# A three-layer graph network: the rows of 24 gathers leave SyncE, and twelve gathers a layer are issued ahead of the last block

## The diff under test

SyncE reads no rows any more: all 391 pairs of a layer are gathered by GpSimd. The rows of the new `x` are also stored a second time, without block 0, to `y1` and `y2`, whose last row is zero. In layers two and three the first six pairs (`AHEAD`, twelve tiles) are gathered from there: an edge whose source is in block 0 gets the zero row (`idx2`). These gathers wait for the stores of the 48 other blocks, not for that of block 0. A 0/1 matrix (`hot`) of 128 nodes by 128 edges is made for each of the twelve tiles from the node numbers, in columns of `acc` whose blocks are closed; once block 0's rows are there, TensorE multiplies it by them (`first_block`) and VectorE adds the product to the gathered rows (`first_rows`). The last two pairs' sums are added earlier and in another order, with the last pair's two tiles in two banks, and the stores of blocks and the loads of `x` are issued some steps earlier.

```diff
@@ -84,19 +83,20 @@
     XR, SR, TR, AR = 12, 8, 3, 6
     XB, XT, TB = 4, 2, 4
     PAD = 1000000
-    BY_ROW = (((117, 207, 297, 387), (117, 207, 297, 387), (117, 207, 297, 387)),
-              ((), (), ()))
-    LISTS = (24, 34)
     BR = 196
     HW = 12
     HIGH = -4096
 
     x1 = nc.dram_tensor("x1", (N, D), F32).ap()
     x2 = nc.dram_tensor("x2", (N, D), F32).ap()
+    y1 = nc.dram_tensor("y1", (N - 127, D), F32).ap()
+    y2 = nc.dram_tensor("y2", (N - 127, D), F32).ap()
     attr_t = nc.dram_tensor("attr_t", (NG, 64, 512), F32).ap()
     HR = 128 * R * NB
     sums = nc.dram_tensor("sums", (HR + 128, D), F32).ap()
     xs = [x_in, x1, x2, out]
+    others = [None, y1, y2]
+    AHEAD = 6
 
     order, _, _, blocks, starts, first = plan()
...
@@ -149,7 +149,9 @@
         bad = sb("bad", [128, 2])
         flag = sb("flag", [1, 1], I32)
         mask = sb("mask", [128, 1], I32)
-        zcol = sb("zcol", [128, 1])
+        zcol = sb("zcol", [128, 2])
+        idx2 = sb("idx2", [128, 2, 2 * AHEAD], I32)
+        node = sb("node", [128, 1])
         ones = sb("ones", [128, 1])
         eps = sb("eps", [128, 1])
...
@@ -241,51 +244,6 @@
 
             return head_tile(order[n // 4]) + n % 4
 
-        def by_row(l, q):
-
-            for f in range(2):
-                if q in BY_ROW[f][l]:
-                    return f, BY_ROW[f][l].index(q)
-            return None
-
-        pairs = [(l, q) for l in range(L) for q in range(NP) if by_row(l, q) is None]
-        place_of = {p: i for i, p in enumerate(pairs)}
-        starts_row = [384 * (NB - 1), 384 * (NB - 2)]
-        row_buf = [acc[:, :, a:a + D] for a in starts_row]
-        row_list = [acc[:, :, a:a + D].bitcast(I32) for a in starts_row]
-        row_pack = [acc[:, :, a + D:a + D + 128].bitcast(U16) for a in starts_row]
-        row_words = [acc[:, :, a + D:a + D + 128].bitcast(I32) for a in starts_row]
-
-        def rows_of(l, q):
-
-            if by_row(l, q):
-                return row_buf[by_row(l, q)[0]]
-            a = 2 * place_of[l, q] % XR
-            return xg[:, a:a + 2, :]
...
@@ -308,7 +266,7 @@
         def mix_step(l, k, m):
 
             if m == 0 and k == NB - 1:
-                return NP - 2
+                return NP - 1
             return starts[k] + (2 * m if wide(l, k) else 1 + m)
 
         def products(k, m):
@@ -316,15 +274,39 @@
             b = pD[m // 2] if k < NB - 1 else (pT, pT, pE[0], pE[1])[m]
             return b[0:rows(k), 256 * (m % 2):256 * (m % 2) + 256]
 
+        def sums_bank(l, q, i):
+
+            V = l * NP + q
+            return pA[(V + (i if q == NP - 1 else 0)) % 2]
+
         def acc_by(k):
 
             return min(NT, 2 * (starts[k] - 2))
 
+        def twice(K, i):
+
+            return sum(n % NB < NB - 1 for n in range(i, min(K, NB * (L - 1)), TB))
+
+        hosts = [16, 12]
+        assert blocks[0:2] != hosts and all(2 * reach[b] > 40 for b in hosts)
+        hosts_k = [blocks.index(b) for b in hosts]
+        assert max(starts[k] for k in hosts_k) + 6 < 366
+
+        def hot(j):
+
+            b, h, c = hosts[j // 6], j // 3 % 2, 128 * (j % 3)
+            return acc[:, h, 384 * b + c:384 * b + c + 128]
+
+        def hot_group(i):
+
+            b, h = hosts[i // 2], i % 2
+            return acc[:, h, 384 * b:384 * b + 384]
+
         def slot(l, j):
 
             return 4 * ((l * NQ + j // 4) % (SR // 4)) + j % 4
 
-        end = starts[-1] + 20
+        end = starts[-1] + 16
 
 
 
@@ -604,35 +586,25 @@
                 else:
                     eng.wait_ge(s_no, k + 1)
                 eng.dma_start(xs[l + 1][128 * blocks[k]:128 * blocks[k] + n, :], t[0:n, K % TB, :]).then_inc(s_xo[K % TB], 16)
+                if l < L - 1 and k < NB - 1:
+                    a = 128 * (blocks[k] - 1)
+                    eng.dma_start(others[l + 1][a:a + n, :], t[0:n, K % TB, :]).then_inc(s_yo[K % TB], 16)
 
             for g in range(3):
                 load_attr(g)
 
-            def load_lists(f, l):
-                eng.wait_ge(s_d1, NB * l + f + 1)
-                for i, q in enumerate(BY_ROW[f][l]):
-                    for h in range(2):
-                        p, b, c = list_spot(i, h)
-                        a = 128 * tile(2 * q + h)
-                        eng.dma_start(row_list[f][p:p + 1, b, 128 * c:128 * c + 128],
-                                      src[a:a + 128].rearrange("(q p) -> q p", q=1)).then_inc(s_sr[f], 16)
-
-            numbers = []
-
-            def load_rows(l, i, r0, r1):
-                if r0 == 0 and i == 0:
-                    eng.wait_ge(s_pk[0], 2 * l + 2)
-                elif r0 == 0:
-                    eng.wait_ge(s_sc, l * NT + 2 * (BY_ROW[0][l][i - 1] + 1))
-                for r in range(r0, r1):
-                    if r % 16 == 0:
-                        numbers[:] = load_numbers(0, SP, i, r)
-                    eng.dma_start(row_buf[0][r % 128:r % 128 + 1, r // 128, :],
-                                  xs[l][bass.ds(numbers[r % 16], 1), :]).then_inc(s_row[0][l], 16)
+            def load_sources(l):
+                for k in hosts_k:
+                    eng.wait_ge(s_d1, NB * l + k + 1)
+                for j in range(2 * AHEAD):
+                    a = 128 * tile(j)
+                    n = min(128, E - a)
+                    eng.dma_start(hot(j)[:, 0:n].bitcast(I32), src[a:a + n].rearrange("(q p) -> q p", q=1)
+                                  .broadcast_to([128, n])).then_inc(s_br0, 16)
 
             def fast():
                 for l in range(L):
-                    late = (15, 12, 17)[l]
+                    late = (13, 9, 15)[l]
                     for q in range(-4, end):
                         if l == 0 and q % 2 == 0:
...
@@ -653,15 +625,12 @@
                                 load_x0(1)
                         if q == 8 and l:
                             load_weights(l)
-                        for f in range(2):
-                            if q == LISTS[f] and BY_ROW[f][l]:
-                                load_lists(f, l)
-                        if row_range(0, l, q):
-                            load_rows(l, *row_range(0, l, q))
-                        for k in starting(q, 11 if l else 14):
+                        if q == 370 and l < L - 1:
+                            load_sources(l)
+                        for k in starting(q, 8 if l else 12):
                             if k + XB < NB:
                                 load_x(l, k + XB)
-                        for k in starting(q, 11):
+                        for k in starting(q, 9):
                             if l == L - 1 and k + 2 < NB:
                                 load_x0(k + 2)
@@ -689,37 +658,43 @@
             eng.memset(ones[:, :], 1.0).then_inc(s_cst, 1)
             eng.memset(mask[:, :], HIGH).then_inc(s_cst, 1)
             eng.memset(eps[:, :], 1e-5).then_inc(s_cst, 1)
+            eng.iota(node[:, :], [[0, 1]], base=0, channel_multiplier=1,
+                     allow_small_or_imprecise_dtypes=True).then_inc(s_nd, 1)
             eng.memset(diff[:, :], 0.0).then_inc(s_df, 1)
             for i, (fill, b) in enumerate(((0.5, 0), (-0.5, 1), (0.5, -127))):
                 eng.wait_ge(s_df, i + 1)
                 eng.affine_select(out=diff[:, :], in_=diff[:, :], compare_op=ALU.not_equal, fill=fill,
                                   base=b, pattern=[[-1, 128]], channel_multiplier=1).then_inc(s_df, 1)
 
-            def gather(l, q, i):
-                P = place_of[l, q]
-                n = 2 * P + i
-                if P >= XR // 2 and i == 0:
-                    before, pair = pairs[P - XR // 2]
-                    eng.wait_ge(s_sc, before * NT + 2 * (pair + 1))
-                c = tile(2 * q + i)
+            def gather(l, j):
+                n = l * NT + j
+                if n >= XR:
+                    eng.wait_ge(s_sc, 2 * ((n - XR) // 2 + 1))
+                if l and j < 2 * AHEAD:
+                    rows_in, rows_at = others[l], idx2[:, 1, j:j + 1]
+                else:
+                    rows_in, rows_at = xs[l], idx[:, tile(j):tile(j) + 1]
                 eng.indirect_dma_start(
-                    out=xg[:, n % XR, :], out_offset=None, in_=xs[l],
-                    in_offset=bass.IndirectOffsetOnAxis(ap=idx[:, c:c + 1], axis=0)).then_inc(s_g[n % XR], 16)
+                    out=xg[:, n % XR, :], out_offset=None, in_=rows_in,
+                    in_offset=bass.IndirectOffsetOnAxis(ap=rows_at, axis=0)).then_inc(s_g[n % XR], 16)
 
             eng.wait_ge(s_src, 16)
-            for l, q in pairs[0:XR // 2]:
-                gather(l, q, 0)
-                gather(l, q, 1)
+            for j in range(XR):
+                gather(0, j)
 
             def fast():
                 for l in range(L):
                     if l:
+                        eng.wait_ge(s_zr, 32)
+                        eng.wait_ge(s_i2, 6)
+                        for i in range(TB):
```

(168 more changed lines are left out.)

## What the kernel has to compute

```python
ew = edge_attr @ edge_w + edge_b                      # 100000 x 32 @ 32 x 256
inv_cnt[i] = 1 / max(segment_sum(edge_type == i, dst), 1)
for l in range(3):
    msg = relu(x[src] * ew)
    out = 0
    for i in range(3):                                # the relation of an edge
        h = segment_sum(msg * (edge_type == i), dst)
        out += (h * inv_cnt[i]) @ weights[l, i]
    x = x + relu(out + x @ roots[l] + biases[l])
result = layernorm(x_in + x)
```

## The kernel as it stood

| what | value |
|---|---|
| time, median of 3 runs | 2970.11 us (2967.33 to 2970.14) |
| the profiled execution's own time | 2972.65 us |
| its span | 2970.9 us |
| PE (TensorE) busy | 2606.8 us (88%) |
| DVE (VectorE) busy | 2132.5 us (72%) |
| ACT (ScalarE) busy | 1279.9 us (43%) |
| POOL (GpSimd) busy | 2203.1 us (74%) |
| gathers (L705) | 774 from the input, 1548 from `x1` and `x2`, 947 to 950 ns each |
| idle of POOL ahead of those 1548 | 502.6 us |
| start of the last gather of the kernel | 2953.3 us |
| last store of a block of layer one, of layer two, issued | 1003.47 us, 1983.2 us |

### Profiler output for the unedited kernel

The page is one execution under the profiler, slowest core; times in us unless marked ns, Lnnn a source line. Parts: engine busy times, 40 slices in busy tenths (PEclk is TensorE's granted clock), DMA queues, the critical chain, the costliest instruction groups (busy, mean ns, idle before and its releaser), DMA issues.

```text
span 2970.9 us, 70558 instructions
## 1 busy us (share of the span) xinstructions
PE 2606.8 (88%) x18388; PEld 2393.3 (81%) x18388; DVE 2132.5 (72%) x5995; ACT 1279.9 (43%) x2735; POOL 2203.1 (74%) x2339
## 2 busy tenths in 40 slices
PE   7999999998999788888888888878889888888887
PEld 6888888988989677777787887767778878787877
DVE  6777777877778566666676676656767777777776
ACT  6667776776766322333333333322323323323232
POOL 7777777777777577777777777767777777777775
PEclk9999999999999899999999999988999999999999
DMA  6555656555555445455454544545555555555554
GB/s 171 157 160 159 163 160 161 160 158 158 153 160 159 141 141 147 145 148 148 148 148 147 150 147 148 148 129 156 151 151 158 151 155 155 157 151 158 153 154 122
DMA packets 322184, 452.10 MB, mean 152 GB/s; under 512 B 158839, under 2 KB 209526, under 8 KB 321782
## 3 DMA queue, kind: packets, MB, share of 16 engines
q0 software_dynamic: 111456, 304.50, 36.0%
q1 hardware_dynamic: 209796, 142.86, 16.7%
q10 hardware_dynamic: 530, 0.18, 0.0%
HBM read 402.47 MB, written 44.82 MB: 151 GB/s over the span
## 4 chain that ended last, share of the span: by engine, by line
PE 39%; POOL 22%; DMA 16%; issue 13%; SPq 5%; DVE 3%; ACT 1%; DVEq 0%; POOLq 0%
POOL xg L705 22%; PE bank L890 19%; DMA xg<-x,idx 12%; PE bank L942 9%; PE bank L872 8%; SPq L630 3%; DMA xg<-in_x_dram,idx 2%; PE bank L848 2%; DVE acc L1048 1%; DVE xg L1196 1%; DMA hs<-in_edge_attr_dram 1%; SPq L283 1%; SPq L580 1%; SPq L574 0%; PE bank L915 0%
## 5 line engine op out<-in xcount | busy, mean ns | idle before, releaser
L705 POOL DMA_INDIRECT xg<-x,idx x1548 | 1465.5, 947 | 502.6 <-issue 365.7
L890 PE MATMUL bank<-S,xg 128*128 128x96 f32 x9288 | 1309.1, 286 | 140.4 <-DVE acc L1048 97.8
L791 ACT ACTIVATE xg<-xg 128x512 f32<-128x512 f32 x1161 | 731.1, 630 | 1567.8 <-DVE xg L1196 1558.6
L890 PEld LDWEIGHTS bank<-S,xg 128*128 128x128 f32 x9288 | 1169.6, 197 | 222.6 <-ACT xg L791 195.5
L1196 DVE TENSOR_TENSOR xg<-xg,bank 128x512 f32<-128x512 f32 x1161 | 796.9, 686 | 698.5 <-issue 342.6
L872 PE MATMUL bank<-wsb,at 128*128 128x256 f32 x4692 | 910.1, 317 | 145.4 <-DVE xg L1196 120.2
L705 POOL DMA_INDIRECT xg<-in_x_dram,idx x774 | 735.3, 950 | 247.2 <-issue 201.7
L872 PEld LDWEIGHTS bank<-wsb,at 128*128 128x128 f32 x4692 | 682.9, 196 | 228.1 <-issue 97.0
L1048 DVE TENSOR_TENSOR acc<-acc,bank 128x192 f32 x2346 | 814.5, 347 | 42.5 <-PE bank L890 22.1
L942 PE MATMUL bank<-W,acc 128*128 128x256 f32 (+1 forms) x1764 | 495.4, 404 | 3.1 <-DVE acc L1048 3.1
L942 PEld LDWEIGHTS bank<-W,acc 128*128 128x128 f32 (+1 forms) x1764 | 379.9, 255 | 4.9 <-DVE acc L1048 3.5
(11 more groups left out here) (69 smaller groups left out, 756.7 us busy)
## 6 DMA issues: line engine op xcount, KB each, us to landing
at<-attr_t SPq DMA_DIRECT2D x390, 128.0 KB
acc<-x SPq DMA_DIRECT2D x2048, 1.0 KB
attr_t<-at SPq DMA_DIRECT2D x195, 128.0 KB
xg<-x,idx POOLq DMA_INDIRECT x1548
acc<-in_x_dram SPq DMA_DIRECT2D x1024, 1.0 KB
hs<-in_edge_attr_dram SPq DMA_DIRECT2D x194, 64.0 KB
xg<-in_x_dram,idx POOLq DMA_INDIRECT x774
x<-t SPq DMA_DIRECT2D x96, 128.0 KB
```

Of the source, the lines that this page charges most:

```text
L705: eng.indirect_dma_start(out=xg[:, n % XR, :], out_offset=None, in_=xs[l], in_offset=bass.IndirectOffsetOnAxis(ap=idx[:, c:c + 1], axis=0) ...
L791: eng.activation(v, v, ACT.Relu).then_inc(s_r, 1)
L890: last = eng.matmul(pA[V % 2][:, 192 * i + 96 * h:192 * i + 96 * h + 96], rows_of(l, q)[:, i, 128 * h:128 * h + 128], S[:, slot(l, 2 * q + ...
```

## A guess before measuring

GpSimd was taken to set the pace wherever it gathers: 2970.1 + 30 - 23.5 - 4 - 1 = 2971.6 us. Predicted 2972 us, 8 times in 10 between 2961 and 2983.

## Timing with the edit

About level: a run takes 0.39% more time than it did.

The changed kernel takes 2982.76 us (median of 8 runs, 2980.61 to 2986.32), the kernel before 2971.54 us (2967.33 to 2977.61) beside it: 11.2 us more, ratio 1.0039 (95% interval 1.0029 to 1.005). The profiled execution took 2983.37 us, its span is 2981.6 us.

What follows compares the result with a forecast made beforehand.

Steps and rivals of the forecast that it cites:

- The pace of GpSimd: GpSimd paces wherever it gathers; 24 more gathers there at 1.25 us each cost +30 us.
- pair 0 is collected about 18 us after the last gather of the old layer: At each layer border, the thirteenth gather waits for this collection, so 3 to 5 us stay idle.
- the borders shrink from 31.5 to 8 us: GpSimd's idle time at the two layer borders, partly filled by twelve early gathers each: a gain of 23.5 us.
- The forecast's terms: 2970.1 + 30 (gathers) - 23.5 (borders) - 4 (SyncE's rows) - 1 (end) = 2971.6 us.
- The rival, product and addition: First six pairs after a border run at 3.5 us, not 2.5; GpSimd held 5 us more per border: about 2982 us.
- The slower side: The outcome that the changed kernel is slower, chance 0.34; its strongest way was put at about 2982 us.
- The rows in layer one: VectorE waited 4.31 us for rows by SyncE there; with SyncE free, some 4 us come back.
- The end: The shorter last steps of a layer save about 1 us at the end.

## Review

### Why the prediction was wrong

The forecast was 2971.6 us, no change; measured were 2982.76 us, 0.39% slower.

**The main cause.** At each of the two layer borders of the changed kernel the loads of the first edge attributes of a new layer are issued only behind the last block's store, and the first six pairs, gathered early, can't leave the ring without them. TensorE waited 5.60 and 4.91 us for them at the two borders. With these loads alone issued ahead of the store, the kernel was 3.0 us slower than the kernel before and no longer 11.2 us. So 8.3 of the 11.2 us hang on this wait (with what it cost TensorE behind it), and GpSimd's idle time at the borders fell from 15.10 to 7.31 us.

**The pace of GpSimd: right.** The forecast took every gather at 1.25 us and 24 more gathers for +30 us. The pace in the middle of layer two is the same after, 201 gathers in 250 us. With 24 more gathers on GpSimd and none early, the kernel was 23.2 us slower. In that run's profile the borders had given back 6.7 us and layer one 5.9, which leaves 17.4 of the 30, and its span was 18.1 us longer. What is left is small: the gathers' own durations were some 1.0 us longer in layer two and 1.7 us in layer three of the changed kernel than the count explains.

**The step that failed: pair 0 is collected about 18 us after the last gather of the old layer.** The thirteenth gather, which waits for that, began 23.1 us after the end of the old layer's last gather at the first border (991.66 to 1014.74) and 22.3 us at the second (1978.47 to 2000.72). The forecast had listed what pair 0 waits for: the last block's rows, the products, an addition, a multiplication, a ReLU. It left out the edge attributes, without which TensorE can't make pair 0's edge weights. The timeline before has that wait too (start, duration, instruction, idle before and releaser):

```profile
1004.03 1.75 SPq L586 DMA_DIRECT2D at<-attr_t  x3
...
1006.49 2.08 PE L872 MATMUL bank<-wsb,at 128*128 128x256 f32 x8 [4.10 <-DMA at<-attr_t]
...
1012.62 0.69 DVE L1196 TENSOR_TENSOR xg<-xg,bank 128x512 f32<-128x512 f32 x1 [9.18 <-DMA xg<-x,idx]
```

There nobody felt it: TensorE waited 4.10 us for the attributes and had still made the edge weights long before the first gathered rows came, at 1012.62 us. The change removed the later of two waits and put the earlier one on the path.

It also made that wait longer. From the issue of the loads to TensorE's first product with them it was 2.5 us at both borders before (1004.03 to 1006.49 us) and 2.5 to 2.7 us in the other kernels without early gathers; in the changed kernel it was 4.0 and 3.45 us, and 4.0 and 4.2 us when it ran without product and addition. The early gathers were in flight then. With the 4.10 us that TensorE waited before, the extra 1.5 us makes the 5.60.

With the loads moved ahead of the store, the distances were 18.3 and 19.1 us, near the forecast's 18, in an execution whose last block's products took 1.6 and 1.8 us longer than the changed kernel's.

**What that did to the sum.** The forecast let the borders shrink from 31.5 to 8 us; they shrank to 15.1. So 16.4 us came back and not 23.5. The forecast's terms add up to 1.5 us over the kernel before and 11.2 were measured: 7.1 of the 9.7 us between them are this term.

**The rival, product and addition: real, but the smaller part.** The slower side had been laid to the extra product and addition of the first six pairs, at 3.5 us a pair. They ran at 1.6 to 2.6 us a pair (the products began at 1007.90, 1010.46, 1012.04, 1014.28, 1016.51 and 1018.75 us), and behind the thirteenth gather the ring never held GpSimd up by more than the usual 0.3 us. Leaving both out brought 3.3 us and left the wait for the attributes at 5.58 and 5.70 us. That this rival's 2982 us is so near the time measured is luck.

**The rows in layer one: right in size, with the wrong wait named.** The forecast was that layer one gets 4 us back when no pair waits for SyncE's rows. Its last gather ended 5.45 us later with eight gathers more, so 10 - 5.45 = 4.55 us came back. The wait that the forecast quoted, 4.31 us of VectorE at 988.62 us, lies behind the layer's last gather and lengthened the border; what layer one's gathers had lost was the 5.07 us that GpSimd stood still at 770.97 us, behind VectorE's wait of 3.39 us for SyncE's rows of pair 297. With the rows left out in layer one alone, eight gathers more cost 2.6 us in the whole kernel (interval -0.6 to 5 us), and the first border shrank from 19.27 to 12.15 us.

**The end: not shown.** From the end of the last gather to the end of the span it was 16.6 us before and 15.5 after, 1.1 us less, and 1 was forecast. But it was 18.7 us in another execution with the end of the kernel before, and 15.2 to 18.3 us in three with the end of the changed kernel, so one pair of profiles can't show a microsecond.

**What stays open.** With the attributes early, the borders still had 3.28 and 4.03 us of idle time; product and addition stand between block 0's rows and pair 0's collection, and in the profiled execution the last block's products ran at a lower clock at both borders. The two fixes together weren't tried. The loads of attributes took longer in both profiles in which TensorE waited for them with early gathers in flight; that they did so because they share the DMA engines was not tested.

### What to carry to other kernels

When a change starts the work behind a barrier earlier, list everything that the first item after the barrier needs, also what arrived in time before. The next wait can stand in the trace already, on an engine that isn't on the path: here it was TensorE's 4.10 us for the attributes. And a load that is issued among early gathers may take longer than it did alone, as here 4.0 us and not 2.5. Loads that don't depend on the barrier's result belong ahead of the instruction that waits for it in the issuing queue. Before work is moved off a slow helper queue or onto a saturated engine, price both sides: here a pair by SyncE saved GpSimd 2.5 us, but in layer one about three quarters of that went in waits for its rows (four pairs given back to GpSimd cost 2.6 us and not 10, with an interval of -0.6 to 5 us).

### What the runs showed of the hardware

A wait at a border can cost TensorE more than its length. In the changed kernel TensorE was busy 0.27 of the 5 us from 1001 to 1006 us, and the granted clock in the 6 us behind that was 0.59 of full speed, that is mostly the lower of its two levels (1.2 and 2.4 GHz); with the attributes loaded early, and TensorE busy 4.26 of those 5 us, it was 1.00. Windows view (stretch and its length, then busy time and instructions of PE, PEld, DVE, ACT and POOL, granted clock, DMA share, GB/s), first of the changed kernel, then of the run with the attributes early:

```profile
1001.00:1006.00 5.00, 0.27 (x2) 0.00 (x0) 0.91 (x2) 0.84 (x1) 3.78 (x5) 0.81 0.66 173
1006.00:1012.00 6.00, 5.12 (x20) 4.52 (x21) 1.97 (x4) 0.62 (x1) 0.88 (x1) 0.59 0.69 161
```

```profile
1001.00:1006.00 5.00, 4.26 (x13) 3.31 (x13) 1.86 (x6) 0.79 (x1) 3.78 (x5) 0.70 0.36 105
1006.00:1012.00 6.00, 5.65 (x37) 5.01 (x38) 4.43 (x8) 1.32 (x3) 2.54 (x3) 1.00 0.56 163
```

The first four products of the layer took 1.22 us and not 0.71, the product with block 0's rows 1.91 and not 1.02: another 1.4 us on top of the 5.60. The Trainium skill ("TensorE: Matmul & The Clock Gate", "What's actually happening") says that the throttled state is the default and that activity releases it. These rows agree: 0.59 behind the idle stretch, 1.00 behind the busy one.

Not every such wait had this price at once. In the run with no pair ahead TensorE waited 4.33 us for the same loads and was busy 0.49 of the 4.80 us from 999 to 1003.8 us. The clock was still 1.00 in that stretch, and the first eight products took 1.32 us; in the kernel before, eight products behind a wait of 4.10 us took 2.08 us. With no pair ahead the clock fell later, to 0.50 from 1005 to 1013 us:

```profile
999.00:1003.80 4.80, 0.49 (x3) 0.15 (x1) 1.13 (x3) 0.84 (x1) 0.74 (x1) 1.00 0.30 89
...
1005.00:1013.00 8.00, 2.22 (x11) 2.11 (x11) 2.53 (x4) 1.29 (x3) 5.91 (x7) 0.50 0.62 182
```

The same clock also moved the last block's own products from run to run: twelve of them took 2.90 us in the changed kernel and 4.47 us in the run with the attributes early (clock 0.70 from 1001 to 1006 us). In the 7 us ahead of these stretches TensorE was busy 5.26 us in the one and 4.43 us in the other. The 1.6 us between the two covers the 1.3 us by which the first border's idle time, 3.28 us, was over the 2 expected.

Loads take longer among gathers. In the kernel before, the three loads of attributes were first used 2.5 us after their issue (issued at 1004.03, first used at 1006.49 us), in the changed kernel, with early gathers in flight, 4.0 us (1002.87 to 1006.88 us). The DMA engines' busy share was 0.44 and 0.84 in these stretches, first before, then after:

```profile
1004.00:1006.50 2.50, 0.01 (x1) 0.01 (x1) 0.00 (x0) 0.00 (x0) 0.94 (x1) 0.68 0.44 148
```

```profile
1002.87:1006.88 4.01, 0.01 (x1) 0.01 (x1) 0.00 (x0) 0.00 (x0) 3.10 (x4) 0.66 0.84 204
```

A store of 128 KB to DRAM and the gather that waited for it lay 2.0 us apart before (issued at 1003.47, next gather at 1005.48 us). The Trainium skill ("DMA: Bandwidth & Descriptors", "Anatomy of one DMA — SWDGE (gpsimd) path") puts the fixed cost of a DMA by GpSimd's path at about 2.0 us. The store and the loads went by SyncE's queue, which its fit does not cover; the store's 2.0 us are the same size.
